# A macaron block (feed-forward, attention, feed-forward): sums of squares as 32x32 products, ternary scales read from PSUM, one input queue, weights centred in two halves

### What does this kernel compute?

```python
x = x + 0.5 * ffn(layernorm(x)); x = x + attn(layernorm(x)); x = x + 0.5 * ffn(layernorm(x))

def ffn(x, W_fc, W_proj):                        # W_fc [1024, 256], W_proj [256, 1024]
    w1 = ternary(W_fc)                           # groups of 64 along the last axis
    h = square(relu(x @ w1.T))
    hn = h * rsqrt(mean(square(h), -1) + eps)    # RMS norm over 1024
    return hn @ ternary(W_proj).T

def ternary(w):                                  # scale = mean |w| of the group
    scale = clip(mean(abs(bf16(w)), group of 64), 1e-8)
    return clip(round(w / scale), -1, 1) * scale

def attn(x, Wq, Wk, Wv, Wo):                     # 16 heads, 4 key/value heads, size 16
    ...                                          # rotary on half of each head, softmax, output projection
```

### Which lines change?

The transfer of x moves from ScalarE's queue to the one queue of all other inputs, behind the first weight chunk. The mean over a group comes from a matrix of 1/128 in place of ones; the signed scale is now computed by VectorE from PSUM directly, as the maximum with the floor times the sign, and the mark is made after it. VectorE handles chunk 0 before the statistics of x. Both blocks sum squares by 16 products of 32x32 per pair, four in the four column groups, in place of 4 products of 128x128 (first block) or squares and ones (second). The centring of the q, k and v weights is split in two halves of 192 columns, the second after the last projection, where three filler matmuls stood. In the second block, the residual products and output projections are put in another order. Declarations, banks and constants that follow from this are left out here.

```diff
@@ -61,9 +59,8 @@
 
 
 SUM_BANK = (0, 1)
-TURN_BANK, H_BANK, Y_BANK, SSQ_BANK = (2, 3), (4, 5, 6, 7), (2, 4), 3
-ROWS_BANK = 0
-WC_BANK = (5, 6)
+TURN_BANK, H_BANK, Y_BANK, SSQ_BANK = (2, 3), (4, 5, 6, 7), (2, 4), (3, 0)
+WC_BANK = 5
 XT_BANK, KP_BANK, QP_BANK, RP_BANK = (0, 1), (2, 4), (6, 7), (5, 5)
 KT_BANK, QT_BANK = (0, 2), (1, 3, 5, 5)
 MAX_BANK, ST_BANK, O_BANK, X_BANK = (4, 0, 7), (6, 1, 3, 2), (5, 5, 5, 7), 3
...
@@ -170,7 +163,8 @@
                     "at_done wom_done woc_done xn_done wo_done x_done").split()
         a = {n: sem(f"a_{n}") for n in ATT_SEMS}
         stored = sem("stored")
-        CONSTANTS = 3 + NT + NT * P // QUAD
+        DIAGONALS = 1 + P // QUAD
+        IDENTITIES = DIAGONALS + NT
 
         block = ctx.enter_context(nc.Block())
 
...
@@ -229,7 +223,7 @@
                 if c == 0:
                     e.wait_ge(group_ones_made, 3)
                 if c >= 2:
-                    e.wait_ge(scale_done, c - 1)
+                    e.wait_ge(signed_done, c - 1)
                 e.matmul(ps[:, SUM_BANK[c % 2], :], group_ones[:], w_abs2[:, c, :],
                          start=True, stop=True).then_inc(sum_done, 1)
 
...
@@ -242,15 +236,19 @@
                         if t == NT - 1:
                             mm.then_inc(ln_sem[n]["turned"], 1)
 
-            def centre_weights(k_out):
-
-                if k_out == 0:
+            def centre_weights(half):
+
+                if half == 0:
                     e.wait_ge(wqkv_in, 16)
                     e.wait_ge(centring_made, 2)
-                e.wait_ge(ffn_sem[0]["relu_done"], 2 + k_out)
-                for k in range(KD):
-                    mm = e.matmul(ps[:, WC_BANK[k_out], 0:WCOLS], centring[:, int(k != k_out), :], wqkv[:, k, :],
-                                  start=k == 0, stop=k == KD - 1)
+                    e.wait_ge(ffn_sem[0]["relu_done"], 2)
+                else:
+                    e.wait_ge(a["wc_done"], 1)
+                for k_out in range(KD):
+                    for k in range(KD):
+                        mm = e.matmul(ps[:, WC_BANK, RCOL * k_out:RCOL * k_out + RCOL], centring[:, int(k != k_out), :],
+                                      wqkv[:, k, RCOL * half:RCOL * half + RCOL], start=k_out == 0 and k == 0,
+                                      stop=k == KD - 1, skip_group_check=True)
                 mm.then_inc(a["wcp_done"], 1)
 
             def hidden_pair(ph, pair):
...
@@ -280,54 +278,29 @@
                     if pair == NPAIR - 1:
                         mm.then_inc(s["y_done"], 1)
 
-            def sum_squares(pair):
-
-                s = ffn_sem[0]
+            def sum_squares(ph, pair):
+
+                s = ffn_sem[ph]
                 e.wait_ge(s["u_done"], pair + 1)
                 for m in range(2):
                     for t in range(NT):
-                        part = u[:, pair, S * m + P * t:S * m + P * t + P]
-                        mm = e.matmul(ps[:, SSQ_BANK, P * t:P * t + P], part, part,
-                                      start=pair == 0 and m == 0 and t == 0,
-                                      stop=pair == NPAIR - 1 and m == 1, skip_group_check=True)
+                        for q in range(P // QUAD):
+                            c0 = S * m + P * t + QUAD * q
+                            tokens = u[:, pair, c0:c0 + QUAD]
+                            mm = e.matmul(ps[QUAD * q:QUAD * q + QUAD, SSQ_BANK[ph], QUAD * t:QUAD * t + QUAD],
+                                          tokens, tokens, start=pair == 0 and m == 0 and t == 0,
+                                          stop=pair == NPAIR - 1 and m == 1, skip_group_check=True)
                 if pair == NPAIR - 1:
                     mm.then_inc(s["ssq_done"], 1)
-
-            def sum_rows(pair):
-
-                s = ffn_sem[1]
-                if pair in SQ_ON_DVE:
-                    e.wait_ge(s["sq_dve"], SQ_ON_DVE.index(pair) + 1)
-                else:
-                    e.wait_ge(s["sq_act"], SQ_ON_ACT.index(pair) + 1)
-                if pair == 0:
-                    e.wait_ge(dve_const, CONSTANTS)
-                for m in range(2):
-                    for t in range(NT):
-                        q = NT * m + t
-                        mm = e.matmul(ps[QUAD * q:QUAD * q + QUAD, ROWS_BANK, 0:P], ones[:],
-                                      sq[:, pair, S * m + P * t:S * m + P * t + P], start=pair == 0,
-                                      stop=pair == NPAIR - 1, skip_group_check=True)
-                if pair == NPAIR - 1:
-                    mm.then_inc(s["rows_done"], 1)
-
-            def turn_rows():
-
-                s = ffn_sem[1]
-                e.wait_ge(s["rows_out"], 1)
-                for t in range(NT):
-                    mm = e.matmul(ps[:, ROWS_BANK, P + t:P + t + 1], row_sums[:], pick[:, t:t + 1],
-                                  start=t == 0, stop=t == NT - 1, skip_group_check=True)
-                mm.then_inc(s["rows_turned"], 1)
 
 
             e.wait_ge(filler_made, 1)
             keep_busy(6, H_BANK[3])
             group_sums(0)
-            keep_busy(3, H_BANK[3])
-            group_sums(1)
+            keep_busy(5, H_BANK[3])
             e.wait_ge(ident_made, 2)
             turn(0, TURN_BANK)
+            group_sums(1)
             group_sums(2)
             keep_busy(1, H_BANK[3])
             group_sums(3)
...
@@ -337,23 +310,22 @@
             keep_busy(1, H_BANK[3])
             hidden_pair(0, 1)
             group_sums(5)
-            sum_squares(0)
+            sum_squares(0, 0)
             hidden_pair(0, 2)
             group_sums(6)
             hidden_pair(0, 3)
-            sum_squares(1)
+            sum_squares(0, 1)
+            centre_weights(0)
             group_sums(7)
-            for k in range(KD):
-                centre_weights(k)
             project_pair(0, 0)
-            sum_squares(2)
+            sum_squares(0, 2)
             project_pair(0, 1)
-            sum_squares(3)
+            sum_squares(0, 3)
             project_pair(0, 2)
             project_pair(0, 3)
-
-
-            keep_busy(3, H_BANK[3])
+            centre_weights(1)
+
+
             for t in range(NT):
                 e.wait_ge(ffn_sem[0]["x_done"], t + 1)
                 for k in range(KD):
...
@@ -496,6 +468,8 @@
                     mm.then_inc(a["xn_done"], 1)
 
             def residual(t):
+                if t == 1:
+                    e.wait_ge(ln_sem[2]["bn_done"], 1)
                 e.matmul(ps[:, X_BANK, D * t:D * t + D], ident[:], x[:, t, :], start=t == 0, stop=False,
                          skip_group_check=True)
 
...
@@ -539,26 +513,25 @@
             project_turned(0, 0)
             project_turned(0, 1)
             turn_heads(1)
-            residual(0)
             for k in range(KD):
                 project_turned(1, k)
+            residual(0)
+            project_out(0, 0)
+            project_out(1, 0)
+            hidden_pair(1, 0)
             residual(1)
-            project_out(0, 0)
-            hidden_pair(1, 0)
-            project_out(1, 0)
             hidden_pair(1, 1)
             project_out(0, 1)
             hidden_pair(1, 2)
             project_out(1, 1)
             hidden_pair(1, 3)
             project_pair(1, 0)
-            sum_rows(0)
+            sum_squares(1, 0)
+            sum_squares(1, 1)
             project_pair(1, 1)
-            sum_rows(1)
+            sum_squares(1, 2)
+            sum_squares(1, 3)
             project_pair(1, 2)
-            sum_rows(2)
-            sum_rows(3)
-            turn_rows()
             project_pair(1, 3)
 
 
...
@@ -583,7 +556,6 @@
                 if high_on_act(ph):
                     e.activation(uh[:, pair, :], r[:, pair, :], ACT.Square).then_inc(s["uh_act"], 1)
 
-            e.dma_start(x[:], hidden).then_inc(x_in, 16)
             magnitudes(0)
             magnitudes(1)
             magnitudes(2)
...
@@ -598,9 +570,13 @@
             hidden_pair(0, 2)
             hidden_pair(0, 3)
 
-            for k in range(KD):
-                e.wait_ge(a["wcp_done"], k + 1)
-                e.activation(wc[:, k, :], ps[:, WC_BANK[k], 0:WCOLS], ACT.Copy).then_inc(a["wc_done"], 1)
+            def centred_weights(half):
+                e.wait_ge(a["wcp_done"], half + 1)
+                e.activation(wc[:, :, RCOL * half:RCOL * half + RCOL],
+                             ps[:, WC_BANK, 0:WCOLS].rearrange("p (k c) -> p k c", k=KD),
+                             ACT.Copy).then_inc(a["wc_done"], 1)
+
+            centred_weights(0)
             e.wait_ge(wo_in, 16)
             for gp in range(2):
                 e.activation(wo_c[:, gp, :], wo[:, gp, :], ACT.Copy, scale=-1.0 / D,
...
@@ -612,6 +588,7 @@
             for t in range(NT):
                 e.wait_ge(ln_sem[1]["turned"], t + 1)
                 e.activation(xt[:, :, P * t:P * t + P], halves(ps[:, XT_BANK[t], 0:D]), ACT.Copy).then_inc(a["xt_done"], 1)
+            centred_weights(1)
 
```

(95 more changed lines are left out.)

### What did one profiled run look like?

The page is one execution under the profiler, slowest core; times in us unless marked ns, Lnnn a source line. Parts: engine busy times, 40 slices in busy tenths (PEclk is TensorE's granted clock), DMA queues, the critical chain, the costliest instruction groups (busy, mean ns, idle before and its releaser), DMA issues.

```text
span 74.5 us, 1300 instructions; the slowest of 8 cores (72.3 to 74.5 us)
## 1 busy us (share of the span) xinstructions
PE 64.6 (87%) x469; PEld 50.2 (67%) x469; DVE 48.8 (65%) x124; ACT 46.2 (62%) x95; POOL 19.3 (26%) x27
## 2 busy tenths in 40 slices
PE   2920899999999999986999999999999999999720
PEld 0300365997859993965979959779566899978610
DVE  4911999999999977289399734927013306998240
ACT  3302999999999402478989865866822449890400
POOL 5900045555547631304349200000000000000120
PEclk9999559999999999999999999999999999999995
DMA  0799899100000000000000000000000000000004
GB/s 0 197 184 283 266 294 343 62 0 0 4 9 0 0 0 0 0 0 4 0 0 0 9 0 0 0 0 0 0 0 9 0 0 0 0 0 9 0 0 141
DMA packets 2022, 3.38 MB, mean 45 GB/s; under 512 B 352, under 2 KB 608, under 8 KB 2016
## 3 DMA queue, kind: packets, MB, share of 16 engines
q1 hardware_dynamic: 1872, 3.03, 14.8%
q10 hardware_dynamic: 144, 0.26, 1.2%
HBM read 3.03 MB, written 0.26 MB: 44 GB/s over the span
## 4 chain that ended last, share of the span: by engine, by line
issue 48%; DVE 26%; DMA 9%; POOL 6%; ACT 5%; POOLq 1%; PE 1%; DVEq 1%
DMA x<-hidden 9%; DVE prob L742 7%; DVE w_signed L750 4%; DVE ul L769 3%; POOL xn L980 2%; DVE prob L749 2%; DVE bn L708 2%; DVE x L800 2%; POOL q_parts L977 2%; ACT q_st L640 2%; ACT q_parts L627 2%; ACT k_st L634 1%; POOLq L75 1%; DVE xl L757 1%; POOL gain L942 1%
## 5 line engine op out<-in xcount | busy, mean ns | idle before, releaser
L937 POOL TENSOR_TENSOR w<-prob,w_signed 128x512 fp32r<-128x512 bf16 x8 | 9.9, 1239 | 12.8 <-DVE w_signed L750 12.8
L880 DVE TENSOR_REDUCE nmax<-ps 128x2 fp32r<-128x512 f32 x16 | 10.1, 683 | 2.4 <-PE ps L419 2.4
L645 ACT ACTIVATE prob<-ps 128x512 f32<-128x512 f32 x16 | 9.0, 596 | 2.9 <-PE ps L443 2.9
L942 POOL TENSOR_TENSOR gain<-ms,neg_half 128x2 f32<-128x2 f32 x2 | 1.4, 716 | 30.3 <-DVE ms L784 29.1
L277 PE MATMUL ps<-w,uh 128*128 128x256 f32 x32 | 8.7, 306 | 0.0
L224 PE MATMUL ps<-filler 128*128 128x512 bf16 x17 | 6.6, 514 | 1.4 <-DVE filler L803 1.4
L277 PE MATMUL ps<-w,ul 128*128 128x256 f32 x32 | 7.8, 278 | 0.0
L265 PE MATMUL ps<-xh,w 128*128 128x256 f32 x32 | 7.7, 321 | 0.1
L769 DVE TENSOR_TENSOR ul<-u,uh 128x512 fp32r<-128x512 f32 x8 | 7.0, 886 | 0.4
L233 PE MATMUL ps<-prob,group_ones 128*128 128x512 bf16 x8 | 3.8, 473 | 3.5 <-ACT prob L569 3.5
L265 PE MATMUL ps<-xl,w 128*128 128x256 f32 x32 | 6.7, 286 | 0.0
(11 more groups left out here) (110 smaller groups left out, 135.2 us busy)
## 6 DMA issues: line engine op xcount, KB each, us to landing
wfc<-w_fc SPq DMA_DIRECT2D x4, 256.0 KB, 6.6
wproj<-w_proj SPq DMA_DIRECT2D x4, 256.0 KB, 9.2
wqkv<-w_qkv SPq DMA_DIRECT2D x1, 384.0 KB, 9.4
x<-hidden ACTq DMA_DIRECT2D x1, 256.0 KB, 6.4
wo<-w_o SPq DMA_DIRECT2D x1, 256.0 KB, 8.7
y<-x SPq DMA_DIRECT2D x2, 128.0 KB, 1.8
rope_sb<-rope SPq DMA_DIRECT2D x1, 16.0 KB, 8.8
```

The source lines that it names most:

```text
L645: e.activation(prob[:, :, w, :], halves(ps[:, ST_BANK[w % NST], :]), ACT.Exp, scale=HD ** -0.5).then_inc(a["exp_done"], 1)
L880: e.tensor_reduce(nmax[:, hp, t, :], halves(ps[:, MAX_BANK[m % NMAX], :]), AX.X, ALU.max, negate=True).then_inc(a["max_done"], 1)
L937: e.tensor_tensor(chunk_out(c), halves(w_mark[:, c, :]), halves(w_signed[:, c, :]), ALU.mult).then_inc(tern_done, 1)
```

### What were the times without the change?

| what | value |
|---|---|
| median of 3 runs (lowest, highest) | 76.27 us (75.81, 76.59) |
| the profiled execution: time, span of its slowest core | 76.37 us, 74.5 us |
| busy share PE, DVE, ACT, POOL | 87%, 65%, 62%, 26% |
| first feed-forward block: first ul starts, last x update starts | 20.5 us, 28.4 us |
| attention's last projections and second block's first product | 57.7 us, 59.35 us |
| x landed, first weight chunk's magnitudes start | 7.15 us, 6.97 us |
| VectorE, per weight chunk: scale (L742), mark (L749), signed scale (L750) | 0.68, 0.43 to 0.95, 0.41 us |
| TensorE, a pair's squares in the first block (L290, 4 matmuls of 128x128) | 0.97 to 1.09 us |
| GpSimd, gain (L942) | 0.72 us |

### What was predicted before the run?

Bound by VectorE with GpSimd in the ternary stage (0, give or take 0.7 us) and TensorE in the tail (+5.1 + 0.4 - 2.2 = +3.3 us at worst, +1.7 us if quick); 78.4 us expected, range 76.5 to 79.9 us.

### What happened to the run time?

Faster: a run takes 2.9% less time than it did.

The changed kernel takes 74.06 us (median of 6 runs, 73.74 to 74.48) against 76.33 us for the kernel before in the same session: a ratio of 0.9711, interval 0.9675 to 0.9748, so 2.2 to 2.3 us faster. Forecast were 78.4 us, slower than before.

The account below looks back on a forecast made before the run.

Parts of the forecast that it names:

- the two stretches that matter: Ternary stage, bound by VectorE with GpSimd; tail, bound by TensorE from first hidden products at 59.35 us to x's update.
- The cost of the small products: Tail, TensorE: 32 records a pair at 40 to 44 ns, about 5.1 us for four pairs, perhaps 3.5 us.
- The tail was forecast at +1.7 to +3.3 us: End of last projection, which starts the update: +3.3 us from 71.40 us at worst, +1.7 us if products are quick.
- case for the other side: Small products overlap, 3 us for four pairs; start gains 1 us; ends at 76.0 us; faster by over 1%: chance 0.09.
- The removal: Tail, TensorE: sums of rows, wait for ScalarE's copy and turn go, 2.2 us; VectorE's and ScalarE's squares off the path.
- The ternary stage was put at 0: Ternary stage: signed scale made while GpSimd works, about 0.2 us saved a chunk for three chunks; together 0 ± 0.7 us.
- The added 0.27 us of VectorE's work: Ternary stage: the new order adds about 0.25 us of VectorE's work to each of eight chunks.
- The queue: Start: x on the same queue behind the first chunk lets that chunk land up to 1 us sooner.
- the output projection moved ahead: Tail, TensorE: an output projection moved ahead of the hidden products adds 0.4 us.

### Why was the prediction wrong?

It forecast 78.4 us for a kernel that takes 74.06 us, where the kernel before takes 76.33 us (ratio 0.9711). It saw the two stretches that matter, the ternary stage at the start and the tail of the second block, and mis-sized both.

**The main cause of the measured gain is in these two places.** First, the tail: the second block's sum of squares as 32x32 products takes 0.35 us of TensorE a pair and no longer needs ScalarE's copy and a turn, so the stretch from the first projection to the last update fell from 6.80 to 5.2 us on all cores; with the old sum put back it was 6.8 us again and the kernel took 1.7 us more (2.3%). Second, the start: the slowest core's first update came at 26.56 us in place of 28.36 us. Undoing either of two parts takes that back: with x on its own queue again the kernel took 2.6 us more (3.4%), with the old ternary order 2.2 us more (2.9%), of which about 1 us is the start's and the rest goes with a lower granted clock in the middle. The queue alone on the old kernel gave only 0.3 us (0.4%). A third part is needed too, the first block's own 32x32 products, though putting back the old 128x128 ones was not tried (below). The parts don't add up, as undoing any one gives back much of what all gained at the start. A loss of 0.9 to 1.3 us stands against these gains, in the middle.

**The cost of the small products: the term that failed most.** The prediction took 40 to 44 ns a record from rows with 32-column weights and 128 moving columns (sixteen records in 0.64 us, eight in 0.35 us), held that the weight load and a fixed cost set this pace, and came to 1.3 us a pair, or 5.1 us for four. Measured were 0.35 us a pair, 1.4 us for four. Two errors are in it. It divided the covered time by the count although one matmul alone lasts 0.27 us: without that, (0.64 - 0.27)/15 is 25 ns. The rows of weight loads next to it pointed the same way: eight loads of 0.11 us each were covered in 0.16 us, which is 7 ns between starts, and sixteen in 0.38 us, which is 18 ns. And the moving columns do matter: with 128 of them in the new products a record took 30 ns instead of 11 ns until the next work, and the kernel 4.4 us more. The tail was forecast at +1.7 to +3.3 us and came at -1.6 us.

The prediction's case for the other side named this overlap, at 3 us for four pairs, but its sum was off: 3.0 + 0.4 - 2.2 in the tail and 1 us gained at the start give 76.5 us, not the 76.0 us that it states. Neither reaches the measured 74.06 us.

The Trainium skill, TensorE: Matmul & The Clock Gate, "Back-to-back issue gap", has a floor of about 60 cycles, roughly 25 ns, for up to 64 moving columns. Here matmuls with 32 columns, in the four column groups in turn, started 9 ns apart ((0.76 - 0.20)/63, one lasting 0.20 us), so for such a stream the measurement decides. The same page's "Part 3: Packing small matmuls — row/col tiling" says that products at different tile positions overlap in the array, started some 4 ns apart; the trace agrees on the overlap, and its spacing is about twice that.

**The removal was right.** The prediction put 2.2 us on the old sums, the copy and the turn, and said that VectorE's and ScalarE's own squares were off the path. Both hold. 2.2 us out and 1.4 us in make -0.8 us on TensorE (by its last matmul's end it is -1.0 us). The rest of the 1.6 us is a term that wasn't in the sum: before, the update of the first tile had to wait for GpSimd's gain at 71.30 us and began 0.15 us after TensorE's end at 71.25 us; now the gain is there at 68.65 us, and that update begins at 68.89 us, 0.4 us before TensorE ends the second tile's products.

**The ternary stage was put at 0, give or take 0.7 us, and gave 1.8 us on the slowest core, 1.0 us in the median.** The mechanism named was right: the signed scale is made while GpSimd works, and only the mark follows. The size was half: 0.2 us a chunk for three chunks, when the cycle of VectorE and GpSimd takes 1.53 us, and 1.93 us with the old order put back; for the three chunks with a low part it is 2.13 against 2.52 us. The added 0.27 us of VectorE's work was charged in full, but it fell into time in which VectorE had stood behind GpSimd (a mark of 0.95 us that takes 0.42 us alone, a low part of 1.32 us that takes 0.68 us alone).

**The first block's squares were a term put at nothing.** Four matmuls of 128x128 took 0.97 to 1.09 us a pair there, the 32x32 products 0.35 us, and the prediction has no term for it. From GpSimd's third ternary product to the first update it took 13.97 us before and 11.89 us after, where TensorE had its full clock. With the old ternary order put back it was 13.8 us, and with the small products made wide (128 moving columns, 0.95 us a pair) 13.47 us. So each of the two is needed for most of these 2 us. Two low parts moved ahead of the last chunk's product as well, and what that is worth was not tried.

**The queue was said to bring the first chunk up to 1 us sooner; on the slowest core it was 3.1 us.** The profile of one core hid it: there the first chunk's magnitudes start at 6.97 us, on the earliest core at 4.05 us. The metric is the slowest core. With x on a queue of its own, the eight cores started anywhere from 4.05 to 6.97 us (4.3 to 6.5 us when it was put back); in every kernel with one queue, all eight started between 3.2 and 4.1 us. On the slowest core before, x and the first chunk were there within 0.2 us of each other (7.15 and 6.97 us), as if each had waited for both. The Trainium skill, DMA: Bandwidth & Descriptors, "Queues, rings and completion order", says that each DMA engine goes round between the queues it has work for, packet by packet; the trace agrees with it as far as these landings show, and why some cores had 4 us and others 7 us is open.

**What the queue is worth depends on the order of VectorE.** x's statistics first, as before, leave the early chunk lying: 0.3 us gained. Chunk 0 first makes the way from the first chunk to the third ternary product longer, 9.2 to 10.1 us instead of 7.4 us on the slowest core before. With a chunk that lands 3.1 us sooner that pays; with x back on its own queue the slowest core had 9.86 us from a late start at 6.48 us, and the gain was gone.

**The middle was left out.** The second half of the centring stands between the last projection and the transposes of x: they start 0.99 to 1.41 us after the update instead of 0.54 us. The prediction added 0.4 us to the tail for the output projection moved ahead. The tail up to the first projection did not change (5.25 us), as a residual product took the projection's place; but 0.42 us were lost ahead of it, as the other residual product no longer fills a wait of TensorE. Both are read from the trace and were not tried by themselves.

**TensorE's clock.** After the change TensorE stood idle from 6.0 to 8.2 us on core 1, and its granted clock was at the lower level (1.2 GHz) from then to past 14 us; on core 5, idle just as long, and on core 7 it stayed at 2.4 GHz. The two stretches of windows are core 1 and core 7 of the changed kernel (window, length, busy of PE, PEld, DVE, ACT and POOL, PEclk, DMA share, GB/s):

```profile
9.00:11.00 2.00, 1.64 (x5) 0.40 (x3) 1.18 (x2) 1.52 (x4) 0.00 (x0) 0.50 1.08 334
11.00:13.00 2.00, 1.74 (x5) 0.85 (x6) 2.00 (x6) 2.00 (x6) 1.15 (x1) 0.50 0.81 249
```
```profile
9.00:11.00 2.00, 0.96 (x6) 0.32 (x4) 1.61 (x4) 2.00 (x6) 0.00 (x0) 1.00 1.04 333
11.00:13.00 2.00, 1.78 (x12) 1.29 (x11) 2.00 (x6) 2.00 (x5) 1.16 (x1) 1.00 0.94 298
```

The two cores at full clock throughout (5 and 7) have the shortest spans, 70.8 and 71.0 us, and reach the first update at 24.92 and 25.17 us; core 1 reaches it at 26.56 us. From the third ternary product to that update it is 11.89 to 11.90 us on the four cores with full clock from 13 to 15 us, and 12.40 to 12.84 us on the four others, longest where the clock was lowest (0.54 of full on core 1). So of the slowest core's time at the start up to 1.6 us go with the clock. That it is the reason is likely and was not tested. The granted clock on record doesn't show every slow stretch: with x on its own queue again, core 6 has 1.00 throughout, yet three filler matmuls took 1.49 us there, and 0.81 us on core 5 of the changed kernel:

```profile
12.50 1.49 PE L218 MATMUL ps<-filler 128*128 128x512 bf16 x3
```
```profile
10.79 0.81 PE L218 MATMUL ps<-filler 128*128 128x512 bf16 x3
```

Before the change it was the landing of the first chunk that set the slowest cores apart: from its first use to the third ternary product both slowest cores took the same, 7.42 us on core 0 (granted clock at 1.2 GHz from 9 to 11 us) and 7.41 us on core 5 (full on record).

### What carries over to other kernels?

When the cost of a run of short instructions is read from a row that covers several, take off the duration of one before dividing, and look at the row of weight loads beside it: pipelined matmuls in four column groups cost what lies between their starts, here 9 to 27 ns, not the 40 ns of the plain quotient. Where a change touches the same work in two places, price it in both: the first block's squares had no term, and were as needed as the new ternary order. Where the metric is the slowest core, read the landing of the first inputs on all cores before costing a change of queues; the core in the profile is the extreme one. In this ternary stage, work added to VectorE was free where VectorE had waited on GpSimd, so cost the cycle of the two engines, not the busy time of one.

### What did the runs show of the hardware?

- Float32 products with 32-column weights and 32 moving columns, in the four column groups in turn: 9 ns between the starts of records, two records a product; with 128 moving columns 27 ns.
- VectorE's tensor-with-tensor operations in SBUF that start while GpSimd's tensor product runs end 0.3 us (bfloat16) and 0.5 us (float32) behind it: 0.95 us against 0.42 us alone, 1.32 us against 0.68 us alone. The signed scale, whose first input is in PSUM, took 0.68 us beside GpSimd each time.
- Two input queues at the start: the first 256 KB were ready after 4.05 to 6.97 us by core; with one queue, after 3.2 to 4.1 us, on all cores of five kernels.
- Filler matmuls of 512 columns take 0.38 us each at 2.4 GHz and 0.63 us at 1.2 GHz; some took 0.63 us where the granted clock on record was 1.00 throughout (core 6 with x on its own queue, at 12.5 us).
